# Graph layer with gather and segment sum: second map issued one pair step earlier, one-hot rows built a step early

**Profile.** How to read it: one execution, slowest core, us unless ns; L and a number is a source line. 1 busy time by engine, 2 the same in 40 slices (tenths; PEclk the granted TensorE clock), 3 DMA queues, 4 the chain that set the end, 5 groups by cost and what they waited for, 6 DMA issues and landing times. The chain is left out here.

```text
span 2388.9 us, 64593 instructions
## 1 busy us (share of the span) xinstructions
PE 2235.3 (94%) x9333; PEld 1500.4 (63%) x9334; DVE 1718.6 (72%) x4719; ACT 1884.1 (79%) x7078; POOL 1615.8 (68%) x1595
## 2 busy tenths in 40 slices
PE   7989999999999999999999999999999999999987
PEld 7956656666666666666666666666666566666655
DVE  8757777777777777777777777767777666766765
ACT  5878888888888888878778777878777777777765
POOL 1067777777777777777777667767666666666663
PEclk9989999999999999999999999999999999999999
DMA  5423323233332333333223223323222232222222
GB/s 178 147 62 70 69 67 71 69 71 72 70 72 69 73 73 72 71 73 70 70 68 71 69 67 74 70 68 74 70 70 67 68 71 68 68 67 69 70 64 52
DMA packets 252877, 176.29 MB, mean 74 GB/s; under 512 B 147935, under 2 KB 223432, under 8 KB 252854
## 3 DMA queue, kind: packets, MB, share of 16 engines
q0 software_dynamic: 75792, 129.45, 22.2%
q1 hardware_dynamic: 147772, 30.25, 6.5%
q10 hardware_dynamic: 29290, 16.31, 2.3%
HBM read 159.78 MB, written 16.05 MB: 74 GB/s over the span
## 5 line engine op out<-in xcount | busy, mean ns | idle before, releaser
L378 POOL DMA_INDIRECT G<-x_table,idx x1568 | 1605.5, 1024 | 682.6 <-issue 379.4
L447 ACT ACTIVATE work<-bank_b,attr 128x96 f32<-128x96 f32 x6272 | 1526.5, 360 | 451.4 <-ACTq L216 422.8
L839 PE MATMUL bank_c<-work 128*128 128x384 f32 x3136 | 1170.5, 493 | 47.6 <-PEq L216 35.7
L839 PEld LDWEIGHTS bank_c<-work 128*128 128x128 f32 x3136 | 567.1, 190 | 487.8 <-issue 322.1
L771 PEld LDWEIGHTS bank_b<-wfc,hid 128*128 128x128 f32 x3144 | 546.1, 191 | 277.6 <-issue 111.8
L771 PE MATMUL bank_b<-wfc,hid 128*128 128x192 f32 x3144 | 647.8, 329 | 57.9 <-PEq L216 57.0
L688 DVE TENSOR_TENSOR work<-work,G 128x512 f32<-128x512 f32 x784 | 536.8, 685 | 0.0
L687 DVE TENSOR_TENSOR dot<-G,work 128x192 f32<-128x192 f32 x784 | 280.3, 358 | 307.6 <-DVEq L216 284.7
L680 DVE TENSOR_TENSOR work<-iota_f,rel 128x256 f32<-128x256 f32 x784 | 330.6, 422 | 200.6 <-DVEq L216 185.5
L767 PE MATMUL bank_a<-lens,wfc 128*128 128x512 f32 x790 | 406.2, 596 | 4.7 <-PEq L216 4.7
L696 DVE TENSOR_REDUCE work<-dot 128x64 f32<-128x192 f32 x784 | 286.2, 365 | 0.0
(11 more groups left out here) (88 smaller groups left out, 681.4 us busy)
## 6 DMA issues: line engine op xcount, KB each, us to landing
G<-x_table,idx POOLq DMA_INDIRECT x1568
lens<-in_len_T SPq DMA_DIRECT2D x395, 20.0 KB
xin<-in_x SPq DMA_DIRECT2D x14, 560.0 KB, 5.2
x_table<-nodes SPq DMA_DIRECT2D x14, 560.0 KB, 3.3
xw<-in_x ACTq DMA_DIRECT2D x98, 80.0 KB
out<-outs ACTq DMA_DIRECT2D x97, 80.0 KB
idx<-in_src_q SPq DMA_DIRECT2D x396, 2.0 KB
attr<-in_attr_q SPq DMA_DIRECT2D x394, 8.0 KB
```

Of the source, the lines that this page charges most:

```text
L378: pool.indirect_dma_start(out=G[:, n, j, :], out_offset=None, in_=x1, in_offset=bass.IndirectOffsetOnAxis(ap=idx[:, s, h * 2 + j:h * 2 + j ...
L447: op = nc.scalar.activation(wts[:, r, j, c, :], bank_b[h][:, col:col + MID], ACT.Copy, scale=attr[:, s, 2 * h + j, c:c + 1])
L839: op = nc.tensor.matmul(bank_c[:, bass.ds(q, 1), 0:FEAT].rearrange("p o f -> p (o f)"), hot[:, n, j, :], prod[:, n, j].rearrange("p c f -> ...
```

**Starting point.**

| | us |
|---|---|
| median of 3 runs | 2391.47 (2390.55 to 2391.83) |
| profiled execution, its time | 2390.76 |
| profiled execution, its span | 2388.9 |
| TensorE matmul busy | 2235.3 (94%) |
| ScalarE busy | 1884.1 (79%) |
| VectorE busy | 1718.6 (72%) |
| GpSimd busy | 1615.8 (68%) |

**Reference program.**

```python
h = relu(layernorm(x))
x1s, x1v = linear(h)                             # a row of 160 for each node
weight = silu(edge_length @ W_fc1) @ W_fc2       # 10 -> 100 -> 192 for each edge
w0, w1, w2, w3 = split(weight, [64, 64, 32, 32])
gs, gv = x1s[edge_src], x1v[edge_src]
mid0a = w0 * gs * e_s
mid0b = w3 * (einsum('euc,ec->eu', gv, e_v) / sqrt(3))
mid1a = w1[:, :, None] * gs[:, :, None] * e_v[:, None, :]
mid1b = w2[:, :, None] * gv * e_s[:, :, None]
agg = segment_sum(concat(mid0a, mid0b, mid1a, mid1b), edge_dst) / 4
out = x + C_S * self_connection(h) + C_X * linear3(linear2(agg) * attr)
```

**Change tried.** TensorE's order within a quad is shifted: the second half's second map of the next quad and the first map now stand at the head of the quad, ahead of the branch on its word, and the first half's second map of the quad after the next stands ahead of the second pair's sums. The prologue issues one more second map for it, and ScalarE returns one more token at the end. The word of a quad is loaded during the quad before it, into one of two registers. VectorE builds the one-hot of the next pair at the end of a pair rather than at the start of its own, and two of its products change places. ScalarE adds a register to the count of steps of each even quad. The first map itself is the same instruction.

```diff
         def quads(eng, table, quad, between):
             reps = passes(eng)
-            word = eng.alloc_register("quad_word")
+            words = [eng.alloc_register(f"quad_word{s}") for s in range(BQ)]
...
             with eng.Fori(0, reps) as rep:
+                eng.reg_load(words[0], row[0:1, table * QUADS:table * QUADS + 1])
...
                 with eng.Fori(0, BODIES) as g:
                     for s in range(BQ):
-                        eng.reg_load(word, row[0:1, bass.ds(g * BQ + (table * QUADS + s), 1)])
-                        quad(s, g, eng.snap(word), enter, window)
+
+                        def fetch():
+                            eng.reg_load(words[(s + 1) % BQ],
+                                         row[0:1, bass.ds(g * BQ + (table * QUADS + s + 1), 1)])
+
+                        quad(s, g, eng.snap(words[s]), enter, window, fetch)
...
-            def quad(s, g, count, enter, window):
+            late = act.alloc_register("late_windows")
+            act.reg_mov(late, 0)
+
+            def quad(s, g, count, enter, window, fetch):
                 take(act, attr_loaded[s], 16)
                 scale(s, 0)
+                fetch()
                 scale(s, 1)
                 silu(s)
+                if s == 0:
+                    act.reg_add(late, late, count)
+                    count = act.snap(late)
                 with act.If(count > 0):
                     with act.Fori(0, count):
                         advance(enter)
                     act.nop()
-
-            quads(act, 1, quad, advance)
+                if s == 0:
+                    act.reg_mov(late, 0)
+
+            quads(act, 1, quad, lambda enter: act.reg_mov(late, 1))
             act.drain().then_inc(attr_free, 1)
+            act.drain().then_inc(b_free, 1)
...
+            def make_hot(n, cols):
+                return nc.vector.tensor_tensor(hot[:, n], iota_f[:].unsqueeze(1).to_broadcast([P, 2, P]),
+                                               rel[:, cols].unsqueeze(2).to_broadcast([P, 2, P]), ALU.is_equal)
+
             def pair(s, h, g, round_):
                 n = s * 2 + h
-                take(dve, prod_free)
-                nc.vector.tensor_tensor(hot[:, n], iota_f[:].unsqueeze(1).to_broadcast([P, 2, P]),
-                                        rel[:, bass.ds(g * BT + n * 2, 2)].unsqueeze(2).to_broadcast([P, 2, P]),
-                                        ALU.is_equal).then_inc(wts_free, 1)
                 for j in range(2):
                     dve.wait_ge(gathered[n * 2 + j], round_)
                 take(dve, wts_ready)
...
                 nc.vector.tensor_reduce(prod[:, n, :, 0, S:MID], dot[:, h].rearrange("p j c u -> p j u c"),
                                         AX.X, ALU.add).then_inc(prod_ready, 1)
+                take(dve, prod_free)
+                make_hot((n + 1) % BP, bass.ds(g * BT + (n * 2 + 2), 2)).then_inc(wts_free, 1)
...
             second_map(0, 0, len_free)
             second_map(0, 1)
             take(pe, hid_ready)
+            take(pe, b_free)
+            second_map(1, 0)
...
-            def steady(s, enter, window):
-                q = parity(window)
-                take(pe, b_free)
-                second_map(1 - s, 0)
-                take(pe, prod_ready)
-                for j in range(2):
-                    tile_sum(2 * s, j, q)
-                take(pe, hid_ready)
-                second_map(1 - s, 1)
-                first_map(1 - s)
-                take(pe, prod_ready)
-                for j in range(2):
-                    tile_sum(2 * s + 1, j, q)
...
+            def ahead(s, h):
+
+                if h == 0:
+                    take(pe, hid_ready)
+                    second_map(1 - s, 1)
+                    first_map(1 - s)
+                else:
+                    take(pe, b_free)
+                    second_map(s, 0)
+
+            def quad(s, g, word, enter, window, fetch):
+                ahead(s, 0)
+                fetch()
                 with pe.If(word > 0):
-                    stepping(s, word, enter, window)
+                    for h in range(2):
+                        if h:
+                            ahead(s, 1)
+                        take(pe, prod_ready)
+                        for j in range(2):
+                            tile_sum(2 * s + h, j, parity(window))
+                            m = field(pe, word, 2 * h + j)
+                            with pe.If(m > 0):
+                                with pe.Fori(0, m):
+                                    entered(enter(), 2 * s + h, j)
+                                pe.nop()
                     pe.nop()
                 with pe.Else():
-                    steady(s, enter, window)
+                    q = parity(window)
+                    for h in range(2):
+                        if h:
+                            ahead(s, 1)
+                        take(pe, prod_ready)
+                        for j in range(2):
+                            tile_sum(2 * s + h, j, q)
                     pe.nop()
```

More of the change, by code:

```diff
@@ L105, in gnn_kernel @@
         outs = sb("outs", [P, 2, D])
-        rel = sb("rel", [P, TILES])
+        rel = sb("rel", [P, TILES + 2])
         nb = sb("nb", [P, NB + 1])
@@ L633, in _ @@
             dve.wait_ge(dst_loaded, 16)
-            nc.vector.tensor_copy(rel[:], dst_i[:])
+            nc.vector.memset(rel[:, TILES:], 0.0)
+            nc.vector.tensor_copy(rel[:, 0:TILES], dst_i[:])
             dve.drain()
-            nc.vector.scalar_tensor_tensor(out=rel[:], in0=wb[:, 0:TILES], scalar=-float(P), in1=rel[:],
+            nc.vector.scalar_tensor_tensor(out=rel[:, 0:TILES], in0=wb[:, 0:TILES], scalar=-float(P), in1=rel[:, 0:TILES],
                                            op0=ALU.mult, op1=ALU.add)
@@ L687, in pair @@
                 nc.vector.tensor_tensor(dot[:, h], gv, wts[:, n, :, 1:4, S:MID], ALU.mult).then_inc(dot_done, 1)
-                op = nc.vector.tensor_tensor(prod[:, n, :, :, 0:S], wts[:, n, :, :, 0:S],
-                                             G[:, n, :, 0:S].unsqueeze(2).to_broadcast([P, 2, 4, S]), ALU.mult)
+                op = nc.vector.tensor_tensor(prod[:, n, :, 1:4, S:MID], gv,
+                                             wts[:, n, :, 0:1, S:MID].to_broadcast([P, 2, 3, V]), ALU.mult)
                 if h:
                     op.then_inc(idx_free, 1)
-                nc.vector.tensor_tensor(prod[:, n, :, 1:4, S:MID], gv,
-                                        wts[:, n, :, 0:1, S:MID].to_broadcast([P, 2, 3, V]), ALU.mult
+                nc.vector.tensor_tensor(prod[:, n, :, :, 0:S], wts[:, n, :, :, 0:S],
+                                        G[:, n, :, 0:S].unsqueeze(2).to_broadcast([P, 2, 4, S]), ALU.mult
                                         ).then_inc(g_free, 1)
@@ L697, in pair @@
                                         AX.X, ALU.add).then_inc(prod_ready, 1)
-            def quad(s, g, word, enter, window):
+                take(dve, prod_free)
+                make_hot((n + 1) % BP, bass.ds(g * BT + (n * 2 + 2), 2)).then_inc(wts_free, 1)
+            def quad(s, g, word, enter, window, fetch):
                 round_ = dve.snap(g * 16 + 16).with_bounds(min_val=16, max_val=16 * BODIES)
@@ L717, in between @@
                 dve.drain()
+                make_hot(0, slice(0, 2))
                 entered(enter(), slice(TILES - 1, TILES), slice(NB, NB + 1))
+            take(dve, prod_free)
+            make_hot(0, slice(0, 2)).then_inc(wts_free, 1)
             quads(dve, 0, quad, between)
@@ L864, in stepping @@
[L864 to L885, removed]
@@ L887, in quad @@
-            def quad(s, g, word, enter, window):
-                with pe.If(word > 0):
-                    stepping(s, word, enter, window)
+            def ahead(s, h):
+                if h == 0:
+                    take(pe, hid_ready)
[4 more added lines that the diff above has]
+                    second_map(s, 0)
+            def quad(s, g, word, enter, window, fetch):
+                ahead(s, 0)
+                fetch()
+                with pe.If(word > 0):
+                    for h in range(2):
[9 more added lines that the diff above has]
+                                pe.nop()
```

**After the run.** The edit saved 4.6% of the run time.

The changed kernel takes 2280.14 us (median of 4 runs, 2278.48 to 2282.28) against 2391.28 us before: a ratio of 0.9536, 95% interval 0.9519 to 0.9552. That is 111 us less, beyond the faster end of the forecast range. The profiled execution took 2278.48 us, with a span of 2276.7 us.

What follows compares the result with a forecast made beforehand. GpSimd was taken to bound the first third, TensorE to set the pace later. Savings of 45 and 12 us less about 15 us given back made 42 us net: 2391 - 42 = 2349 us, range 2310 to 2386 us.

Steps and rivals of the forecast that it cites:

- Direction and mechanism: On TensorE: work queued ahead of the branch and the word loaded early cover its waits; 0.77 for faster.
- The first third: First third of the run: GpSimd's 232 gathers fill 299 of 300 us, and the change makes nothing there shorter.
- the sum of what can be saved: TensorE's waits: four fifths of 57.0 us plus a third of 35.7 us, less about 15 us, net 42 us.
- idle before the second map: TensorE's waits before the second map, 57.0 us in all: four fifths, 45 us, saved.
- idle before the sums: TensorE's waits before the sums, 35.7 us in all: a third, 12 us, saved.
- given back: About 15 us lost: one-hot goes ahead of the carried rows, and the second map waits for a later scaling.
- the window steps and what waits for them: Late in the run: 69 of 300 us left beside 231 us for 48 quads, a good part of it waiting.
- The rival way, slower behind ScalarE's window copies: TensorE stops before sums for scalings put off: 0.6 us for each of 97 windows, 2405 us; 0.11 for slower.

**Why the prediction was right in kind and wrong in size.**

**The main cause.** The kernel became 111 us faster because TensorE, which sets the pace from about 1060 us on, waits less. For each quad (four tiles of edges) it applies two maps and sums, in order, and branches on a word that holds the quad's window steps. With TensorE's order alone put back, and all else as changed, the kernel took 2373.3 us, a ratio of 0.9925 to the kernel before: 93 of the 111 us come from that order, about 18 us from the parts on ScalarE and VectorE, which were not separated. Both halves of the order are needed. Queuing a second map ahead of the branch, with the word loaded early, but without the greater depth, gained 19 us over that kernel; depth without it gained 39 us; both together 93 us. The first half alone moves the wait: TensorE's idle time before the second map fell from 63.3 to 16.1 us, and that before the sums rose from 19.5 to 47.9 us. Depth alone left 61.2 us before the second map and 4.2 us before the sums. With both, 16.3 and 10.2 us are left. One limit: the kernel without the depth also had the first map away from the head (0.65 us of matmuls there instead of 1.51 us), so its 19 us may be too little for a full head.

**Direction and mechanism: held, with the weights wrong.** The prediction said that after a quad with steps TensorE stood 1.23 us between its sums and the next second map, while the loop's end, the word's load and the branch went by, and that work queued ahead of the branch would cover it. In the trace after, a gap at such a place is 0.26 us, and the waits before the second map sum to 16.0 us instead of 57.0 us. Putting every word's load back to its quad's head alone cost 28 us. The prediction gave the weights that come a pair earlier only a small part, 12 of 57 us. The runs give it more: the greater depth alone, with TensorE's load and branch still ahead of its work, gained 39 us over the kernel with the old order. It also said that no matmul is added; four are, for the extra second map of the prologue (1.3 us).

**The first third: held.** The prediction gave it no gain, as GpSimd's gathers fill it: 459 gathers between 160 and 760 us before, 460 after. By 1060 us the counts are 681 and 688, so 7 gathers of 1.29 us, 9 of the 111 us, are won up to there.

**The step that failed: the sum of what can be saved.** It was built on two lines of the list of waits and on guessed fractions of them.

| term | forecast | measured |
|---|---|---|
| idle before the second map | 45 us saved | 41.6 us (57.9 to 16.3) |
| idle before the sums | 12 us saved | 37.4 us (47.6 to 10.2) |
| idle before carried rows and the first map | none | 4.3 us saved (18.8 to 12.7; 4.7 to 6.5 against it) |
| gaps counted as busy | none | 28.4 us saved (2235.3 to 2206.9 busy) |
| given back | 15 us | not seen |

The first term was sized well. The second was sized at a third of the wait before the sums, as if the lead were a side effect; 37.4 us of idle time went, three times the forecast. Not all of that is the depth: with TensorE's order put back the idle time before the sums was 19.5 us, so the parts on ScalarE and VectorE end 28.1 us of it when they stand alone, and yet bring about 18 us. The gaps counted as busy were left out altogether: a listed wait is shorter than the gap, as the modelled end of the last matmul reaches into it (0.75 us listed where 0.99 us were lost). The Trainium skill's "Perfetto Trace Analysis", section "Tensor Engine Instruction (MATMUL, LD_WEIGHTS)", says that a matmul's end in a profile is estimated from its size and not observed; this trace agrees, by those 0.99 and 0.75 us.

The trace before held a better sum. The prediction took 231 us of 300 late in the run for the quads and left 69 us to "the window steps and what waits for them", but did not take the steps' own work off. Lines of that trace:

```profile
2093.19 1.45 PE L839 MATMUL bank_c<-work 128*128 128x384 f32 x4
...
2097.93 1.45 PE L839 MATMUL bank_c<-work 128*128 128x384 f32 x4
2099.64 0.91 PE L794 MATMUL bank_c<-work,hotx 128*128 128x384 f32 x2 [0.26 <-PEq L216]
...
2101.66 0.82 PE L771 MATMUL bank_b<-wfc,hid 128*128 128x192 f32 x4
```

A quad without gaps is 4.74 us (the sums at 2093.19 us to those at 2097.93 us), a step 2.02 us (the carried rows at 2099.64 us to the second map behind it at 2101.66 us). Between 1060 and 2260 us there are 401 pairs (1604 sum matmuls, four to a pair), so 200.5 quads, and 70 steps. 200.5 x 4.74 + 70 x 2.02 = 1092 us of 1200: an estimate of 108 us as the most to be won in that stretch alone, where the forecast expected 42 us in all. Measured over the same 401 pairs, the changed kernel took 87 us less.

**The give-back: wrong.** The prediction charged 15 us for the one-hot that now goes ahead of the carried rows, and for a second map that waits for a later scaling. The idle time before the carried rows fell (18.8 to 12.7 us), and with the one-hot put back to the start of its own pair the kernel took 2276.4 us, a ratio of 0.9510 (0.9494 to 0.9526) beside 0.9536 (0.9519 to 0.9552) with it early: the early one-hot gained nothing there, and a cost of some us is not excluded.

**The rival way, slower behind ScalarE's window copies: did not happen.** By it TensorE would stop before each pair's sums for a scaling put off behind those copies, 0.6 us for each of 97 windows (added to 2349 us that makes 2407 us, not 2405 us). The wait before the sums fell from 35.7 to 3.1 us. In TensorE's order the second map before the second pair's sums does wait for a later scaling, but the wait before second maps fell in total.

**What sets the pace now.** TensorE's idle time in the main loop's four largest groups is 45.7 us of the whole run, and GpSimd's gathers with their issue fill the stretch from 1060 to 1360 us, too (231.43 us busy and 226 issues of 0.31 us in 300 us). TensorE's matmul busy share went from 94% to 97% while the time fell by 4.6%. The Trainium skill's "Perfetto Trace Analysis", section "Identifying the Most-Contended Engine", warns that matmul busy time is no good measure of the distance to the engine's limit and names the share of peak arithmetic and the weight loads' share instead; the trace agrees in that 28.4 us of the gain stood under busy. Here the weight loads' share went from 63% to 66%, which is the speed-up itself (1500 us in both traces, over 2388.9 and 2276.7 us).

**What to carry to other kernels.**

When an engine reads a word and branches on it in each round, load the word a round early and put work that does not depend on it ahead of the branch; and give the in-order engine enough depth that its neighbours' detours are absorbed. Do both: here one of them alone got 19 or 39 us, both got 93 us. A listed wait is no measure of the gain: work at the head alone ended 47.2 us of idle time before the second map and gained 19 us, as most of it came back before the sums, while the whole change gained more than its two listed waits held. To size such a change, count the stretch's units, price each by a gapless one from the trace and take that from the stretch; it gives the most that can be won, here an estimate of 108 us where 87 us came.

**What the runs showed of the hardware that was not expected.**

Reading a word and branching on it costs little on average here and much where nothing covers it. In one place it stood as 1.23 us between TensorE's sums and its next second map, which itself takes 0.65 us. Over the 392 quads the kernel lost 28 us (0.07 us for each) with the words loaded at the quad's head on every engine, and 54 us with TensorE's branch and load both ahead of its work. And TensorE's busy time hid at least 28.4 us of gaps in a span of 2389 us, a third of what its listed idle time fell by.
